# The last row block of a two-layer gated graph network, finished in two parts of 256 columns per half

## The diff under test

The ring has 11 slots instead of 10, and the gates' input has one buffer instead of two, so its writers wait for the gates of the row before instead of the one before that. Row block 0 is closed last instead of row block 6. Its last two chunks (2 and 7, eight units) are gone through twice from the ring: first for columns 0 to 255 of each half into the accumulators `open`, then for columns 256 to 511 into `shared`. Each part is a row of its own with all steps on its span. In the two parts the gates come in the order r, z, n instead of r, n, z, and the turned rows go to the part's own accumulator bank. For every layer-two row the mean and variance come from `bn_stats` and `bn_aggr` on VectorE, eight of each for a whole row and four for a part; the two reductions and GpSimd's mean and square steps are gone. The two parts are centred and scaled on VectorE, GpSimd takes their root, and the sync engine stores each part by itself.

```diff
-RING = 10
+RING = 11
...
-          "OSHSESESEEDS", "ESHSESESEEDSES", "EEEEEHEEEEEEEE"]
+          "OSHSESESEEDS", "ESHSESESEEDSES", "EEEEEHEEEEEEE"]
...
-             (5, 7, "shared"), (0, 1, "open"), (0, 2, "open"), (0, 7, "open"), (2, 7, "shared"), (4, 7, "open"),
-             (6, 7, "shared")]}
+             (5, 7, "shared"), (2, 7, "open"), (4, 7, "shared"), (6, 7, "open"), (0, 1, "shared"),
+             (0, (2, 7), ("open", "shared"))]}
...
+WHOLE, PARTS = (0, HALF), ((0, HALF // 2), (HALF // 2, HALF))
...
+def rows_before(row):
+
+    return row.index - (row.span[0] > 0)
...
-        gate_in = sb("gate_in", [P, 2, CH])
+        gate_in = sb("gate_in", [P, CH])
...
+                    if u.span[0]:
+                        continue
                     if u.load >= RING:
                         sp.wait_ge(unit_used, ring_used[u.load - RING])
                     sp.dma_start(ring[:, u.load % RING, :], source).then_inc(ring_loaded[u.load % RING], 16)
...
-            last = rows[-1]
-            sp.wait_ge(norm_ready, NB)
-            sp.dma_start(out[last.q], summed(last).rearrange("p t d -> p (t d)")).then_inc(stored[1], 16)
+            for n, row in enumerate(rows[-2:]):
+                sp.wait_ge(last_ready, n + 1)
+                sp.dma_start(by_half(row, out[row.q]), part[:, row.q, span(row)].rearrange("p (h c) -> p h c", h=2)
+                             ).then_inc(stored[1], 16)
...
             def close(row):
                 g = groups[row.group]
                 dve.wait_ge(unit_used, row.end)
-                dve.wait_ge(gates_ready, 3 * (row.index - 1))
+                dve.wait_ge(gates_ready, 3 * rows_before(row))
...
-                    ins = dve.tensor_tensor(closing[own(h), :], pairs[g.pair][h][own(h), :], part[own(h), row.q, :], ALU.add)
+                    ins = dve.tensor_tensor(closing[own(h), at], pairs[g.pair][h][own(h), at], part[own(h), row.q, at],
+                                            ALU.add)
...
+            def statistics(row):
+                n = row.index - N1
                 dve.wait_ge(h_taken, n + 1)
-                dve.tensor_reduce(stats[:, n, 0, :], summed(row), AX.X, ALU.add).then_inc(mean_ready, 1)
-
-            def variance(row):
+
+                for t in range(tiles(row)):
+                    ins = dve.bn_stats(moments[:, n % 2, t, :], summed(row)[:, t, :])
+                then_next(ins)
+                for t in range(tiles(row)):
+                    ins = dve.bn_aggr(stats[:, n, t, :], moments[:, n % 2, t, :])
+                ins.then_inc(mean_ready, 1)
+                dve.wait_ge(mean_ready, n + 1)
+                dve.tensor_scalar(root[:, n, 0:tiles(row)], stats[:, n, 0:tiles(row), 1], EPS, None, ALU.add).then_inc(var_ready, 1)
+
+            def center_last(row):
                 n = row.index - N1
...
+                dve.tensor_tensor(summed(row), summed(row), spread(row, stats[:, n, 0:tiles(row), 0]),
+                                  ALU.subtract).then_inc(last_centered, 1)
...
                 pool.wait_ge(mean_ready, n + 1)
-                then_next(pool.tensor_scalar(stats[:, n, 1, :], stats[:, n, 0, :], 1.0 / D, None, ALU.mult))
-                then_next(pool.tensor_tensor(summed(row), summed(row), spread(stats[:, n, 1, :]), ALU.subtract))
-                pool.tensor_tensor(squared(row), summed(row), summed(row), ALU.mult).then_inc(squares_ready, 1)
...
+                pool.tensor_tensor(summed(row), summed(row), spread(row, stats[:, n, :, 0]), ALU.subtract).then_inc(centered, 1)
...
-                    done = pe.matmul(pairs[pair][h][own(to), :], (hr if by_h else xr)[:, u.chunk, j, :], tile_of(u, t, h),
+                    done = pe.matmul(pairs[pair][h][own(to), u.span[0]:u.span[1]], (hr if by_h else xr)[:, u.chunk, j, :], tile_of(u, t, h),
                                      start=(u.n, at) in sum_begins, stop=(u.n, at) in sum_ends)
...
+                order = "rnz" if row.span == WHOLE else "rzn"
```

More of the change, by code:

```diff
@@ L43 @@
          9: [(1, 3, "open"), (1, 6, "open"), (3, 6, "shared"), (1, 7, "open"), (3, 7, "shared"), (5, 6, "shared"),
-             (5, 7, "shared"), (0, 1, "open"), (0, 2, "open"), (0, 7, "open"), (2, 7, "shared"), (4, 7, "open"),
-             (6, 7, "shared")]}
+             (5, 7, "shared"), (2, 7, "open"), (4, 7, "shared"), (6, 7, "open"), (0, 1, "shared"),
+             (0, (2, 7), ("open", "shared"))]}
 LAST_H = "open"
+WHOLE, PARTS = (0, HALF), ((0, HALF // 2), (HALF // 2, HALF))
 PASSES, LOAD, X_LOAD, LANDING, HANDOVER = 0.43, 2.49, 0.8, 2.0, 0.08
+PART_LENGTH = 0.6
 LENGTH = dict(ODD=1.2, SAVE=1.3, V=1.3, SIG_R=0.7, SIG_Z=1.4, TANH=0.75, RELU=0.65, SPREAD=3.4,
-              FLUSH=2.9, CLOSE=2.9, OPEN=1.4, SUM=1.4, PRE=1.5, MIX=1.45, NORM=1.4, VAR=0.9, LAST=4.6,
-              NEXT_X=0.8, KEEP_V=1.3, CENTER=2.5, ROOT=4.0, GATES=2.85, TURN=0.75)
+              FLUSH=2.9, CLOSE=2.9, OPEN=1.4, SUM=1.4, PRE=1.5, MIX=1.45, NORM=0.75, STATS=2.1, LAST_CENTER=0.7, LAST_ROOT=2.0, LAST_SCALE=0.7,
+              NEXT_X=0.8, KEEP_V=1.3, CENTER=1.1, ROOT=4.0, GATES=2.85, TURN=0.75)
 ENGINE = dict(GATES="PE", TURN="PE", ODD="ACT", V="ACT", SIG_R="ACT", SIG_Z="ACT", TANH="ACT", RELU="ACT", SPREAD="DVE",
-              SAVE="DVE", FLUSH="DVE", CLOSE="DVE", OPEN="DVE", SUM="DVE", PRE="DVE", MIX="DVE", NORM="DVE",
-              VAR="DVE", LAST="DVE", NEXT_X="POOL", KEEP_V="POOL", CENTER="POOL", ROOT="POOL")
-Unit = namedtuple("Unit", "n kind q row chunk part tiles halves load held run first last")
+              SAVE="DVE", FLUSH="DVE", CLOSE="DVE", OPEN="DVE", SUM="DVE", PRE="DVE", MIX="DVE", NORM="DVE", STATS="DVE",
+              LAST_CENTER="DVE", LAST_SCALE="DVE", LAST_ROOT="POOL", NEXT_X="POOL", KEEP_V="POOL", CENTER="POOL", ROOT="POOL")
+CAN_WAIT = dict(STATS=1.3, CENTER=0.8, ROOT=0.8, NEXT_X=0.5)
+Unit = namedtuple("Unit", "n kind q row chunk part tiles halves span load held run first last")
 Group = namedtuple("Group", "index kind q pair first last closing before begun")
-Row = namedtuple("Row", "index layer q halves end open_end group")
+Row = namedtuple("Row", "index layer q halves span end open_end group")
 def make_schedule():
@@ L108, in make_schedule @@
                 of, c, pair = next(early)
-                place(of, c, (0, 1, 2, 3), ("E", of, pair, phase), pair)
+                if type(pair) is tuple:
+                    for p, span in zip(pair, PARTS):
+                        for each in c:
+                            place(of, each, (0, 1, 2, 3), ("E", of, span, phase), p, span=span)
+                else:
+                    place(of, c, (0, 1, 2, 3), ("E", of, pair, phase), pair)
             if kind == "L":
@@ L116, in make_schedule @@
     keys = sorted((key for key in members if key[0] in "HEL"), key=lambda key: members[key][-1])
+    in_parts = {u["q"] for u in places if u["span"] != WHOLE}
     groups, on_pair, begun = [], {}, set()
@@ L123, in make_schedule @@
         groups.append(Group(index, u["kind"], u["q"], u["pair"], members[key][0], members[key][-1],
-                            u["kind"] != "L" and key[-1] == N1, None, had))
+                            u["kind"] != "L" and key[-1] == N1 and (u["span"] != WHOLE or u["q"] not in in_parts),
+                            None, had))
     for key in sorted(keys, key=lambda key: members[key][0]):
@@ L132, in make_schedule @@
         in_ring = u["held"] is None
-        units.append(Unit(n, u["kind"], u["q"], u["row"], u["chunk"], u["part"], u["tiles"], u["halves"],
+        if u["span"] == PARTS[1] and n == run[0]:
+            load -= len(run)
+        units.append(Unit(n, u["kind"], u["q"], u["row"], u["chunk"], u["part"], u["tiles"], u["halves"], u["span"],
                           load if in_ring else None, u["held"], keys.index(u["run"]) if u["run"] in keys else None,
@@ L139, in make_schedule @@
         own = [u for u in units if u.row == i]
-        rows.append(Row(i, 0, q, halves, own[-1].n + 1, [u for u in own if u.kind in "OD"][-1].n + 1, None))
+        rows.append(Row(i, 0, q, halves, WHOLE, own[-1].n + 1, [u for u in own if u.kind in "OD"][-1].n + 1, None))
     for g in groups:
         if g.closing:
-            rows.append(Row(len(rows), 1, g.q, (0, 1), g.last + 1, None, g.index))
+            rows.append(Row(len(rows), 1, g.q, (0, 1), units[g.last].span, g.last + 1, None, g.index))
     return units, groups, rows, order_steps(units, groups, rows)
@@ L177, in order_steps, with length, can_wait @@
     needs = {}
+    def length(step):
+        return LENGTH[step[0]] * (1.0 if step[0] == "FLUSH" or rows[step[1]].span == WHOLE else PART_LENGTH)
+    def can_wait(step):
+        return CAN_WAIT.get(step[0], 0.0) if step[0] in CAN_WAIT and rows[step[1]].span == WHOLE else 0.0
     def add(name, what, *on):
@@ L190, in order_steps @@
         if not g.closing:
-            add("FLUSH", g, unit_end(g.last + 1), *[(("FLUSH", k.index),) for k in groups[:g.index][-1:]],
```

(160 more changed lines are left out.)

108 lines of the change are left out of this document (45 added, 63 removed).

## The program it belongs to

```python
def _ggc(x, adj, W, wih, whh, bih, bhh):
    m = adj @ (x @ W)
    gi = m @ wih.T + bih
    gh = x @ whh.T + bhh
    i_r, i_z, i_n = jnp.split(gi, 3, axis=-1)
    h_r, h_z, h_n = jnp.split(gh, 3, axis=-1)
    r = jax.nn.sigmoid(i_r + h_r)
    z = jax.nn.sigmoid(i_z + h_z)
    n = jnp.tanh(i_n + r * h_n)
    return (1.0 - z) * n + z * x
h = jax.nn.relu(_ggc(x, adj, W1, ...))
h = jax.nn.relu(_ggc(h, adj, W2, ...))
out = _layernorm(x + h, axis=-1)        # eps 1e-5, no scale or shift
```

## Baseline

| | before |
|---|---|
| median of 3 runs | 987.13 us (985.97 to 987.38) |
| the profiled execution | 987.82 us, span 986.0 us |
| TensorE (PE) busy | 946.0 us, 96% |
| VectorE (DVE) busy | 247.0 us, 25% |
| GpSimd (POOL) busy | 74.9 us, 8% |
| ScalarE (ACT) busy | 74.7 us, 8% |
| read from HBM | 390.31 MB, 398 GB/s over the span |
| TensorE waiting for ring loads | 17.9 us (open_acc) and 2.4 us (shared_acc) |

### Profiler output for the unedited kernel

How to read it: one execution, slowest core, us unless ns; L and a number is a source line. 1 busy time by engine, 2 the same in 40 slices (tenths; PEclk the granted TensorE clock), 3 DMA queues, 4 the chain that set the end, 5 groups by cost and what they waited for, 6 DMA issues and landing times.

```text
span 986.0 us, 10525 instructions
## 1 busy us (share of the span) xinstructions
PE 946.0 (96%) x4388; PEld 318.4 (32%) x4388; DVE 247.0 (25%) x434; ACT 74.7 (8%) x116; POOL 74.9 (8%) x86
## 2 busy tenths in 40 slices
PE   6689999999999999999999999999999999999993
PEld 1223433333333333333333333333333333333331
DVE  0022242114122311312310124011340121436366
ACT  1020020001000100100100001000110000112131
POOL 2000000000000000000000000000000000017345
PEclk9999999999999999999999999999999999999997
DMA  9999999999999999999979999999989999999980
GB/s 363 421 421 420 421 420 421 421 421 420 421 421 421 419 421 420 420 391 423 420 316 382 392 421 420 411 401 422 421 341 384 393 421 421 421 421 421 422 355 32
DMA packets 55757, 393.09 MB, mean 399 GB/s; under 512 B 6400, under 2 KB 6432, under 8 KB 8608
## 3 DMA queue, kind: packets, MB, share of 16 engines
q1 hardware_dynamic: 54288, 388.26, 95.6%
q0 software_dynamic: 1424, 4.17, 1.1%
HBM read 390.31 MB, written 2.10 MB: 398 GB/s over the span
## 4 chain that ended last, share of the span: by engine, by line
PE 81%; DMA 16%; DVE 1%; issue 1%; POOL 1%; SPq 0%; POOLq 0%; ACT 0%
PE shared_acc L860 34%; PE open_acc L860 22%; DMA ring<-adj_t 16%; PE ni_acc L860 5%; PE r_acc L860 5%; PE z_acc L860 5%; PE nh_acc L860 5%; PE ni_acc L890 2%; PE z_acc L896 2%; PE r_acc L887 1%; DVE hr L694 0%; PE z_acc L911 0%; DVE part L585 0%; POOL stats L797 0%; POOLq L335 0%
## 5 line engine op out<-in xcount | busy, mean ns | idle before, releaser
L860 PE MATMUL shared_acc<-ring,hr 128*64 128x512 f32 x936 | 367.5, 593 | 0.8 <-DMA ring<-adj_t 0.8
L860 PE MATMUL shared_acc<-ring,xr 128*64 128x512 f32 x744 | 323.8, 592 | 1.6 <-DMA ring<-adj_t 1.6
L860 PE MATMUL open_acc<-ring,xr 128*64 128x512 f32 x896 | 209.2, 601 | 17.9 <-DMA ring<-adj_t 17.9
L860 PEld LDWEIGHTS shared_acc<-ring,xr 128*64 128x64 f32 x744 | 101.7, 137 | 203.0 <-issue 203.0
L860 PEld LDWEIGHTS shared_acc<-ring,hr 128*64 128x64 f32 x936 | 115.2, 137 | 36.6 <-issue 36.6
L860 PEld LDWEIGHTS open_acc<-ring,xr 128*64 128x64 f32 x896 | 68.7, 138 | 148.0 <-issue 147.9
L780 POOL TENSOR_TENSOR z_gate<-z_gate,x_keep 128x512 f32<-128x512 f32 (+1 forms) x9 | 11.4, 1268 | 817.5 <-ACT z_gate L530 817.5
L523 ACT ACTIVATE r_gate<-r_acc,bias_sum 128x512 f32<-128x512 f32 (+1 forms) x17 | 11.7, 687 | 643.7 <-PE r_acc L887 643.7
L860 PE MATMUL r_acc<-ring,hr 128*64 128x512 f32 x184 | 60.0, 592 | 0.0
L860 PE MATMUL z_acc<-ring,hr 128*64 128x512 f32 x184 | 60.0, 592 | 0.0
L860 PE MATMUL open_acc<-held,xr 128*64 128x512 f32 x248 | 56.5, 594 | 3.0 <-DMA held<-adj_t 2.9
(11 more groups left out here) (98 smaller groups left out, 574.1 us busy)
## 6 DMA issues: line engine op xcount, KB each, us to landing
ring<-adj_t SPq DMA_DIRECT2D x337, 1024.0 KB, 17.8
held<-adj_t SPq DMA_DIRECT2D x31, 1024.0 KB, 17.0
xr<-x_rows SPq DMA_DIRECT2D x8, 256.0 KB, 17.7
x_keep<-x_pack POOLq DMA_DIRECT2D x8, 256.0 KB, 6.8
out<-part POOLq DMA_DIRECT2D x7, 256.0 KB, 6.4
out<-part SPq DMA_DIRECT2D x1, 256.0 KB, 2.1
part<-wih_t POOLq DMA_DIRECT2D x2, 48.0 KB, 5.9
w_gate<-whh_t POOLq DMA_DIRECT2D x2, 48.0 KB, 6.1
```

The costliest lines, as they stand in the source:

```text
L860: done = pe.matmul(pairs[pair][h][own(to), :], (hr if by_h else xr)[:, u.chunk, j, :], tile_of(u, t, h), start=(u.n, at) in sum_begins, st ...
```

## A guess before measuring

TensorE was taken to bound the kernel until its last product, near 964.7 us as before; a tail of 13.8 us instead of 21.3, with about 0.3 given back, led to 980.0 us, 8 times in 10 between 977.3 and 983.2.

## Measured

About level: a run takes 0.47% less time than it did.

The kernel takes 981.87 us (median of 6 runs, 980.35 to 982.58) against 986.55 us before (6 runs, 985.34 to 987.6). The ratio is 0.9953, 95% interval 0.9943 to 0.9962: 4.7 us less.

The account below looks back on a forecast made before the run.

Parts of the forecast that it names:

- The tail, forecast as 13.8 us, 7.5 less: Serial finish of the last row block behind TensorE's last product: 13.8 us instead of 21.3, 7.5 less.
- The closing sums: First stretch of the tail, from TensorE's last product until the gates begin: 2.97 to 1.9 us.
- the statistics: Tail stretch for the layer-two row's mean and variance: 3.35 to 1.3 us, an estimate with few short instructions instead of five.
- the gates: Tail stretch after the closing sums: 4.7 to 2.4 us, with r and z ahead of n.
- the root with its hand-over: Tail stretch between statistics and scaling: 1.7 us, unchanged.
- TensorE's end near 964.7: End of TensorE's last product: kept near 964.7 us, since the number of product columns stays as it is.
- The 0.3 us set aside: About 0.3 us given back for the first part's steps, which share VectorE and GpSimd with the second part's.
- can save at most a microsecond of waits: The extra ring slot: said to save at most a microsecond of waits.
- the other side: Slower case: last load lands late and 256-column products don't hide weight loads, about 9 us lost, 989 us; slower 0.03.
- Its second half: Part of the slower case: the 256-column products also don't hide their weight loads.
- The one gates' buffer: One buffer for the gates' input: should cost nothing, as layer-two rows are some 10 us apart.

## Looking back

### Why the prediction of 980.0 us was near, and which of its steps missed

- **Main cause.** The kernel gained 4.7 us (986.55 to 981.87) because only half of the last row block's columns is left to finish behind TensorE's last product: that tail measured 12.6 us instead of 21.3. The gain needs the eleventh ring slot as well. With the last row block finished in one part (its gates in the old order) and the slot and all else kept, the kernel took 985.52 us (ratio to before 0.9992, 0.9983 to 1.0001); with the split and 10 slots 987.16 us (1.0006, 0.9996 to 1.0016). Neither alone moves the time by what its interval can show; both together take 4.7 us off.
- **The tail, forecast as 13.8 us, 7.5 less, held roughly.** It measured 12.6, 8.7 less. The closing sums (1.90 us, forecast 1.9) and the statistics (1.30, forecast 1.3) came out as said; the gates took 1.74 instead of 2.4 and the root with its hand-over 1.22 instead of an unchanged 1.7. The 1.3 for the statistics had no row with their price behind it, so that hit is luck. About 1.6 us of the 8.7 are clock: gates of full size took 3.16 us at the full granted clock with the split undone, 4.7 in the profile before. A VectorE pass of 512 columns took 0.69 us and one of 256 took 0.42 to 0.43, so halving the columns does not halve the pass. The Trainium skill, "VectorE: DVE Perf Modes", section on the TRN2 errata, gives (N + 151)/0.96 ns for an fp32 add of two tensors of N columns, which is 0.69 us for 512 and, as an estimate from it, 0.42 us for 256; the trace agrees.
- **The step that failed: "TensorE's end near 964.7".** It came at 966.6. The first part's gates (1.45 us) and turn (0.37) are TensorE's own work ahead of its end; they had stood in the tail before, and the sum took them off there without putting them back. Then the first part needs all eight of its loads about 10 us before the end (956.49 against 966.61), and TensorE waited 1.2 us for the last of them. With two loads of the last phase left out this wait was gone, TensorE ended 1.3 us earlier and the time was 979.97 us, 1.9 less. The 0.3 us set aside for the parts' collision on VectorE and GpSimd were the wrong kind of give-back: with the split undone TensorE ended 3.45 us earlier (963.16, itself 1.6 before the old kernel's 964.73), 0.4 of which is not assigned.
- **The second step that failed: the slot "can save at most a microsecond of waits".** Back at 10 slots the split kernel lost 5.3 us. The prediction counted TensorE's waits in the profile before, but the slot also acts on the end: with it the pauses of the transfers cost less, 1.4 us less near 430 us, 1.6 less between 490 and 570, 1.9 less between 615 and 670 and nothing between 710 and 790, and the last load landed 5.0 us earlier in the traced pair (956.36 against 961.31). With 10 slots TensorE then waited 3.2 us for the last loads instead of 1.2 and lost another 1.7 to the 1.2 GHz level behind the waits. With 10 slots and two loads of the last phase left out the time fell from 987.16 to 981.5 us, so a large part of the loss is that landing. How large is not shown: 2.0 us of the 7.3 between these two traces stood before the first load that was left out, most of it waits near 576 us, where both kernels had run the same loads.
- **The mechanism of the other side was half right.** A late landing was named as the strongest way to a slower kernel. It happened mildly, 1.2 us, and with 10 slots more strongly, 3.2 us. Its second half did not: the 256-column products hide their weight loads, at 2.59 us for 24 instructions, 108 ns each, against 3.43 for 16, 214 ns, at 512 columns. The same section of "VectorE: DVE Perf Modes" in the Trainium skill lists a product of N columns at 6 + N cycles of 2.4 GHz, by estimate 109 and 216 ns; the trace agrees.
- **The one gates' buffer** was forecast to cost nothing. No wait of the new trace names it, but it was not put back alone.

So a tail that shrank by 8.7 us became a gain of 4.7, where 7.1 was forecast (987.13 to 980.0): by the profile pair 6.8 of it is left, and the two profiled executions happen to lie on opposite sides of their medians (1.3 above, 0.9 below). That 980.0 came within 1.9 us of 981.87 is in part luck: in the profiles the misses nearly cancel, 1.2 us more off the tail than forecast against 1.6 us more at TensorE's end than the 0.3 set aside.

### What to carry to other kernels

When a tail is cut by finishing the last tile in parts, book the first part's steps as work ahead of the bottleneck engine's end, and ask when its last input is needed: walking the same inputs twice pulls that moment forward by a whole pass (here 64 products of 108 ns, 6.9 us). A ring slot is not priced by the waits in front of the bottleneck engine alone: add up what the pauses of the transfers cost with and without it (5.0 us less here in the traced pair), and ask whether anything waits for the last landing. Change such things together, and then undo each alone: here the split without the slot, or the rest without the split, would have been thrown away as no gain.

### What the runs showed of the hardware that was not expected

- In the kernel with 10 slots two waits of 1.6 us, with 1.1 us of products between them, were followed by the 1.2 GHz level (granted clock 0.50 from 962 to 964 us, 0.76 from 964 to 966) and cost 1.7 us more than the waits themselves; a single wait of 1.2 us left the clock at 1.00.
- Eight statistics instructions of 64 columns took 1.11 us and their eight aggregations 0.64 in the kernel that finishes its last row block in one part; from the first of them to the root 2.07 us passed (974.60 to 976.67), against 3.35 us with the reductions, the mean and the squares of the last row before.
- GpSimd's power of 128x4 numbers took 1.11 us in the last part, that of 128x8 2.04 us where the last row block is finished in one part and 1.67 us in the kernel before.
